# Macaron block on one core: small weights turned by TensorE, gates of the first and last pass spread by TensorE, loads and instruction orders of both ends changed

**Profiler page.** How to read it: one execution, slowest core, us unless ns; L and a number is a source line. 1 busy time by engine, 2 the same in 40 slices (tenths; PEclk the granted TensorE clock), 3 DMA queues, 4 the chain that set the end, 5 groups by cost and what they waited for, 6 DMA issues and landing times.

```text
span 1583.1 us, 40702 instructions
## 1 busy us (share of the span) xinstructions
PE 1479.5 (93%) x13632; PEld 1333.7 (84%) x13632; DVE 1179.6 (75%) x4771; ACT 1128.6 (71%) x3400; POOL 779.8 (49%) x789
## 2 busy tenths in 40 slices
...
GB/s 116 64 164 106 174 111 177 121 125 137 122 172 95 192 110 138 129 124 161 121 181 102 155 128 116 157 124 180 95 176 121 126 138 107 173 82 161 82 20 67
DMA packets 269957, 203.86 MB, mean 129 GB/s; under 512 B 154379, under 2 KB 224421, under 8 KB 269749
## 3 DMA queue, kind: packets, MB, share of 16 engines
...
## 4 chain that ended last, share of the span: by engine, by line
PE 85%; DVE 5%; issue 3%; SPq 2%; DMA 2%; POOL 1%; ACT 1%; ACTq 0%; POOLq 0%; DVEq 0%
PE gb L937 12%; PE gb L939 11%; PE gb L938 11%; PE yb L937 9%; PE yb L939 8%; PE yb L938 8%; PE ptb L1000 7%; PE sb_ L991 6%; PE cxb L1019 4%; PE gb L1029 2%; PE gb L1041 2%; PE gb L1039 2%; PE gb L947 1%; SPq L479 1%; PE yb L1073 1%
## 5 line engine op out<-in xcount | busy, mean ns | idle before, releaser
L563 POOL TENSOR_TENSOR gl<-ag,gh 128x512 fp32r<-128x512 f32 x288 | 379.9, 1320 | 240.3 <-ACT gh L661 239.7
L546 POOL TENSOR_TENSOR pr<-pr,rinv 128x512 f32<-128x512 f32 x256 | 272.2, 1064 | 300.2 <-DVE rinv L822 298.3
L617 ACT ACTIVATE pr<-pr,mx 128x128 f32<-128x128 f32 x1024 | 397.5, 395 | 9.7 <-DVE mx L814 7.0
L937 PE MATMUL yb<-w2h,gh 128*128 128x256 f32 x1152 | 336.8, 292 | 12.4 <-POOL gl L563 12.3
L938 PE MATMUL yb<-w2h,gl 128*128 128x256 f32 x1152 | 324.0, 281 | 0.0
L939 PE MATMUL yb<-w2l,gh 128*128 128x256 f32 x1152 | 324.0, 281 | 0.0
L669 ACT ACTIVATE tt<-gb,b1half 128x512 f32<-128x512 f32 x288 | 195.4, 683 | 153.3 <-PE gb L939 147.7
L814 DVE CUSTOM_DVE_ANT_0 pr<-sb_,mask 128x128 f32<-128x128 f32 x1024 | 235.2, 285 | 53.8 <-issue 34.5
L881 DVE SCALAR_TENSOR_TENSOR ag<-gb,b,gate 128x512 f32<-128x512 f32 x256 | 188.2, 744 | 83.0 <-ACT tt L669 63.2
L661 ACT ACTIVATE gh<-ag 128x512 fp32r<-128x512 f32 x288 | 180.7, 628 | 95.1 <-DVE ag L887 66.8
L937 PE MATMUL gb<-xh,w1h 128*128 128x512 f32 x576 | 243.4, 423 | 2.6 <-DVE ag L881 2.0
...
## 6 DMA issues: line engine op xcount, KB each, us to landing
gate<-gates_pair SPq DMA_DIRECT2D x256, 256.0 KB, 3.7
ks<-qk_dram SPq DMA_DIRECT2D x256, 128.0 KB, 3.0
qs<-qk_dram SPq DMA_DIRECT2D x512, 64.0 KB, 2.6
...
```

The source lines that it names most:

```text
L546: nc.gpsimd.tensor_tensor(pr[:, k], pr[:, k], rinv[:, k, :].unsqueeze(2).to_broadcast([P, NP, P]), ALU.mult).then_inc(a_pn, 1)
L563: nc.gpsimd.tensor_tensor(gl[:, k, :], ag[:, k, :], gh[:, k, :].bitcast(F32), ALU.subtract).then_inc(f_gl, 1)
L617: nc.scalar.activation(pr[:, k, r, :], pr[:, k, r, :], ACT.Exp, bias=mx[:, k, r:r + 1], scale=-1.0, accum_out=rsum[:, k, r:r + 1]).then_in ...
L937: nc.tensor.matmul(dst, ah, bh, start=start, stop=False, **kw)
```

**Old kernel.**

| | before |
|---|---|
| measured time, median of 3 | 1589.93 us (1588.89 to 1590.38) |
| profiled execution | 1584.86 us, span 1583.1 us |
| TensorE (PE) busy | 1479.5 us, 93% |
| VectorE (DVE) busy | 1179.6 us, 75% |
| ScalarE (ACT) busy | 1128.6 us, 71% |
| GpSimd (POOL) busy | 779.8 us, 49% |
| load of one batch of x, 512 KB, from issue to landing | 4.1 us (median) |
| read-back of one gate row to all partitions, 256 KB | 3.7 us (median) |

**Computes.**

```python
x = x + 0.5 * ffn(layernorm(x))
x = x + attention(layernorm(x))        # 16 heads of 16, causal window of 64
x = x + 0.5 * ffn(layernorm(x))

def ffn(X):                            # E = 8 experts, K = 2, h = 128
    shared = silu(X @ sW1 + sb1) @ sW2 + sb2
    activation = sqrt(softplus(X @ routing_W.T + expert_bias))
    combine = the two largest activations of a token, zero elsewhere
    hdn = silu(X @ rW1[e] + rb1[e])
    return shared + sum over e of combine[:, e] * (hdn[e] @ rW2[e] + rb2[e])
```

**Modification.**

- Routing weights and first-layer biases are loaded by rows and transposed by TensorE (step Wt) into PSUM, instead of being loaded element by element.
- The large expert weights are split in two halves (1r and 1t, 2r and 2t), staged in other buffers, and the loads are issued in another order; the clearing of `qs` and `va` goes from VectorE to GpSimd.
- In pass p of batch 0 and pass q of batch 15 the gates are not sent through DRAM. For each expert TensorE multiplies a selecting column, broadcast to 128 columns, with the transposed gates (B0 to B7), into the attention's PSUM banks, and ScalarE copies the result to `gate` (K0 to K7).
- The lists of steps at both ends and in the middle are ordered anew.

```diff
 HEAD = {
     "PE": """
-pX0=0 pX1=0 pL=0 pH0=0 pC=0 pY0=0 pH1=0 pH2=0 pH3=0 pH4=0 pH5=0 pY1=0 pH6=0 pY2=0 pH7=0 pY3=0 pH8=0 pY4=0
-pX0=1 pY5=0 pX1=1 pY6=0 pL=1 pY7=0 pH0=1 pY8=0 pC=1 pY0=1 aX0=0 aX1=0 pH1=1 Q00=0 Q01=0 V0=0 V1=0 Q10=0
...
+Wt=0 pX0=0 pX1=0 pL=0 pH0=0 pH1=0 pH2=0 pC=0 pB0=0 pB1=0 pB2=0 pH3=0 pB3=0 pB4=0 pY0=0 pH4=0 pB5=0 pB6=0
+pY1=0 pH5=0 pB7=0 pH6=0 pY2=0 pY3=0 pH7=0 pH8=0 pY4=0 pY5=0 pX0=1 pX1=1 pY6=0 pY7=0 pL=1 pH0=1 pY8=0 pY0=1
+aX0=0 aX1=0 pC=1 Q00=0 Q01=0 V0=0 pH1=1 pH2=1 Q10=0 Q11=0 V1=0 pY1=1 pY2=1 pH3=1 pH4=1 pH5=1 pH6=1 pY3=1
+S0=0 pY4=1 S1=0 pY5=1 S2=0 pY6=1 S3=0 P0=0 pH7=1 P1=0 S4=0 pH8=1 pX0=2 S5=0 P2=0 U1=0 pX1=2 S6=0 P3=0 S7=0
...
     "ACT": """
-Whrw=0 pN2=0 Wh1s=0 Wh2s=0 pxh0=0 pxh1=0 Wh2r=0 Wh1r=0 Whvo=0 Whqk=0 pt0=0 pen=0 pgh0=0 pcr=0 pct=0 pN2=1
-pt1=0 pt2=0 pgh1=0 pt3=0 pt4=0 pgh2=0 pt5=0 pgh3=0 pt6=0 pgh4=0 pgh5=0 pt7=0 pt8=0 pgh6=0 pxh0=1 pgh7=0
...
+Whrw=0 Wh1s=0 pN2=0 pxh0=0 pxh1=0 Wh1r=0 Wh1t=0 Wh2r=0 Wh2s=0 pt0=0 pen=0 Wh2t=0 pt1=0 pct=0 pgh0=0 pK0=0
+pt2=0 pK1=0 pK2=0 pgh1=0 pt3=0 pK3=0 pK4=0 Whvo=0 pgh2=0 Whqk=0 pK5=0 pK6=0 pgh3=0 pt4=0 pt5=0 pK7=0 pgh4=0
+pt6=0 pgh5=0 pN2=1 pt7=0 pt8=0 pgh6=0 pgh7=0 pxh0=1 pxh1=1 pgh8=0 pt0=1 pen=1 pgh0=1 aN2=0 axh0=0 axh1=0
...
     "DVE": """
-Wlrw=0 pN1=0 pN1=1 Wl1s=0 Wl2s=0 pxl0=0 pxl1=0 Wb=0 Wl2r=0 pLr=0 Wlvo=0 pLq=0 pR1=0 Wl1r=0 pa0=0 pR2=0 pg0=0
-Wz=0 Wlqk=0 pa1=0 pa2=0 pg1=0 pg2=0 pa3=0 pg3=0 pa4=0 pg4=0 pa5=0 pg5=0 pa6=0 pg6=0 pa7=0 pg7=0 pxl0=1 pa8=0
...
+pN1=0 Wlrw=0 Wl1s=0 pxl0=0 pxl1=0 Wl1r=0 pLr=0 pLq=0 pR1=0 Wl2r=0 Wl2s=0 pR2=0 pa0=0 Wl1t=0 pg0=0 pa1=0
+pg1=0 pa2=0 Wl2t=0 pg2=0 pa3=0 Wb=0 pg3=0 Wlvo=0 Wlqk=0 pa4=0 pN1=1 pg4=0 pa5=0 pg5=0 pa6=0 pg6=0 pa7=0
+pg7=0 pa8=0 pxl0=1 pg8=0 pxl1=1 pLr=1 pLq=1 pT=0 pa0=1 aN1=0 pg0=1 pR1=1 pN1=2 pR2=1 axl0=0 axl1=0 ql00=0
...
     "SP": """
-LX=0 LX=1 LW2r=0 LW2s=0 LWvo=0 LW1s=0 LWqk=0 LW1r=0 LWb2=0 pG1=0 psp0=0 psp1=0 psp2=0 psp3=0 psp4=0 psp5=0
-psp6=0 psp7=0 LX=2 pG1=1 psp0=1 psp1=1 psp2=1 psp3=1 psp4=1 QW0=0 VS=0 ST00=0 QW1=0 ST01=0 psp5=1 psp6=1
...
+LX=0 LW1s=0 LW1r=0 LW2s=0 LW2r=0 LX=1 LWb2=0 LWvo=0 LWqk=0 LX=2 pG1=1 psp0=1 psp1=1 psp2=1 psp3=1 QW0=0
+psp4=1 psp5=1 ST00=0 ST01=0 QW1=0 VS=0 psp6=1 psp7=1 ST10=0 ST11=0 LX=3 pG1=2 psp0=2 psp1=2 psp2=2 psp3=2
...
 TAIL = {
     "PE": """
...
-qY2=14 qY3=14 P14=15 qH7=14 qY4=14 qY5=14 qH8=14 P15=15 qY6=14 qY7=14 U13=15 U15=15 qY8=14 O0=15 O1=15
-qX0=15 qX1=15 qL=15 qH0=15 qY0=15 qC=15 qH1=15 qH2=15 qH3=15 qH4=15 qH5=15 qY1=15 qH6=15 qY2=15 qH7=15
-qY3=15 qH8=15 qY4=15 qY5=15 qY6=15 qY7=15 qY8=15
...
+qH6=14 qH7=14 qY3=14 qY4=14 P14=15 qH8=14 qY5=14 qY6=14 P15=15 U13=15 qY7=14 qY8=14 U15=15 O0=15 O1=15
+qX0=15 qX1=15 qL=15 qH0=15 qY0=15 qC=15 qH1=15 qH2=15 qH3=15 qB0=15 qB1=15 qB2=15 qB3=15 qH4=15 qH5=15
+qB4=15 qB5=15 qY1=15 qH6=15 qH7=15 qY2=15 qY3=15 qH8=15 qB6=15 qY4=15 qY5=15 qB7=15 qY6=15 qY7=15 qY8=15
...
-        b2f = pt[:, 0, 0:D]
+        b2f = pr[:, 0, 0:2, :].rearrange("p r k -> p (r k)")
+        small = x2.rearrange("p t d -> p (t d)")[0:NE, 0:KC * P + HID]
...
+        raw2 = pt[:, :, :].rearrange("p k l -> p (k l)")
+        turned = sb_[:, :, :].rearrange("p r k -> p (r k)")
...
+            if k in ("1r", "1t"):
+                e = 1 if k == "1r" else 1 + E // 2
+                return (p1[:, e:e + E // 2].rearrange("p e k m -> p (e k m)"),
+                        raw[:, (e - 1) * KC * P:(e - 1 + E // 2) * KC * P])
...
+            if k in ("2r", "2t"):
+                e = 1 if k == "2r" else 1 + E // 2
+                return (p2[:, e:e + E // 2].rearrange("p e d -> p (e d)"),
+                        raw2[:, (e - 1) * D:(e - 1 + E // 2) * D])
...
+        by_pe = {("p", 0), ("q", B - 1)}
+
+        def ns(s, b):
+
+            return sum(x not in by_pe for x in passes[:nth(s, b)])
...
+            apart_ |= {(x + k, b) for x, b in by_pe for k in ["G1", "cr"] + ["sp%d" % m for m in range(E)]}
...
+        def spread_to(m):
+
+            return sb_[:, :, :].rearrange("p r k -> p (r k)") if m % 2 == 0 else ptb[:]
...
+                if s == "Wz":
+                    nc.gpsimd.memset(qs[:].bitcast(F32), 0.0).then_inc(w_zero, 1)
+                    pool.wait_ge(w_lo, max(lo_done("1r"), lo_done("1t")))
+                    nc.gpsimd.memset(va[:], 0.0).then_inc(w_zero, 1)
...
-            for c in range(KC):
-                act.dma_start(rwf[:, c, :], routing_w[:, c * P:(c + 1) * P].rearrange("e p -> p e"),
-                              allow_slow_non_contiguous=True).then_inc(w_in[0], 16)
...
+            act.dma_start(small[0:E, 0:KC * P], routing_w).then_inc(w_small, 16)
+            act.dma_start(small[0:1, KC * P:], sb1.rearrange("(a p) -> a p", a=1)).then_inc(w_small, 16)
+            act.dma_start(small[1:NE, KC * P:], rb1).then_inc(w_small, 16)
...
-            act.dma_start(b1[:, 0:1], sb1.rearrange("(p a) -> p a", a=1)).then_inc(w_b1, 16)
-            act.dma_start(b1[:, 1:NE], rb1.rearrange("e p -> p e"), allow_slow_non_contiguous=True).then_inc(w_b1, 16)
...
+                        act.wait_ge(w_smt, 1)
+                        nc.scalar.activation(rw[:, :, 0:E], turned[:, 0:KC * E].rearrange("p (k e) -> p k e", k=KC),
+                                             ACT.Copy).then_inc(w_hi, 1)
...
+                elif s[1] == "K":
+                    n, m = nth(s, b), int(s[2])
+                    act.wait_ge(f_gpe, E * (s[0] == "q") + m + 1)
+                    wait(act, f_a, NE * (n - 1) + m + 6 if m < 4 else NE * n + m - 2)
+                    nc.scalar.activation(gate[:, m % 4, :], spread_to(m), ACT.Copy).then_inc(f_gk, 1)
...
+                        if (s[0], b) in by_pe:
+                            dve.wait_ge(f_gk, E * (s[0] == "q") + e)
+                        else:
+                            dve.wait_ge(f_gate[m], 32 * ns(s, b) + 16 * ((e - 1) // 4) + 16)
...
+                if s == "Wt":
+                    pe.wait_ge(w_small, 48)
+                    for c in range(KC):
+                        nc.tensor.transpose(turned[:, c * E:(c + 1) * E], small[0:E, c * P:(c + 1) * P], ident[0:E, 0:E])
+                    nc.tensor.transpose(turned[:, KC * E:KC * E + NE], small[:, KC * P:], ident[0:NE, 0:NE]) \
+                        .then_inc(w_smt, 1)
...
+                elif s[1] == "B":
+
+                    n, m = nth(s, b), int(s[2])
+                    if m == 0:
+                        pe.wait_ge(w_sel, 1)
+                        pe.wait_ge(f_cth, n + 1)
+                    if m > 1:
+                        pe.wait_ge(f_gk, E * (s[0] == "q") + m - 1)
+                    nc.tensor.matmul(spread_to(m), sel[:, m:m + 1].to_broadcast([P, P]), cft[:], start=True, stop=True) \
+                        .then_inc(f_gpe, 1)
...
```

More of the change, by code:

```diff
@@ new lines @@
+qg0-6 ri8-5 mx10-5 ri9-5 pT-4 aN1-4 mx11-5 qa1-6 qg1-6 ri10-5 qa2-6 pxl0-3 qg2-6 mx12-5 pxl1-3 ctl0-5 qa3-6
+axl0-4 qg3-6 qa4-6 ri11-5 qg4-6 ri12-5 axl1-4 pLr-3 pLq-3 ql00-4 ql01-4 pR1-3 qa5-6 qg5-6 mx13-5 pR2-3
+mx14-5 ri13-5 qa6-6 ql10-4 qg6-6 mx15-5 vl0-4 ri14-5 ri15-5 qa7-6 qg7-6 qa8-6 qg8-6 pa0-3 ql11-4 pg0-3 mx0-4
+qT-6 mx1-4 ri0-4 ctl1-5 mx2-4 ri1-4 vl1-4 ri2-4 aR0-5 mx3-4 pa1-3 pg1-3 aR1-5 ri3-4 mx4-4 qN1-5 pa2-3 ri4-4
+pg2-3 pa3-3 pN1-2 pg3-3 mx5-4 pa4-3 pg4-3 ri5-4 mx6-4 pa5-3 qxl0-5
@@ new lines @@
+qL=0 S3=1 pH6=2 P1=1 pH7=2 S4=1 P2=1 pH8=2 U1=1 qH0=0 S5=1 P3=1 pY4=2 U3=1 S6=1 pY5=2 P4=1 S7=1 pY6=2 P5=1
+pY7=2 qC=0 U5=1 S8=1 P6=1 S9=1 P7=1 pY8=2 U7=1 qH1=0 qH2=0 qH3=0 pX0=3 qY0=0 pX1=3 P8=1 S10=1 qY1=0 S11=1
+aX0=2 aX1=2 pL=3 S12=1 qY2=0 Q00=2 Q01=2 qY3=0 P9=1 qH4=0 P10=1 U9=1 S13=1 qH5=0 qH6=0 P11=1 Q10=2 S14=1
+qH7=0 P12=1 U11=1 S15=1 qY4=0 V0=2 P13=1 qH8=0 P14=1 Q11=2 qY5=0 P15=1 qY6=0 pH0=3 qY7=0 S0=2 qY8=0 pC=3
+U13=1 U15=1 S1=2 V1=2 pY0=3 S2=2 P0=2 O0=1 S3=2 pH1=3 P1=2 O1=1 S4=2 pH2=3 pH3=3 S5=2 pH4=3 pY1=3 pH5=3 P2=2
@@ L71 @@
[L71 to L75, removed]
@@ new lines @@
+ex5=1 pgh6=2 pt8=2 qt0=0 pgh7=2 ex6=1 ph4=1 ph5=1 ex7=1 qcr=0 pgh8=2 qct=0 ph6=1 qgh0=0 ex8=1 ph7=1 ex9=1
+pN2=3 qt1=0 cth0=1 qt2=0 pxh0=3 qt3=0 qgh1=0 aN2=2 pxh1=3 ex10=1 qgh2=0 ph8=1 axh0=2 axh1=2 qgh3=0 ex11=1
+pen=3 qh00=2 qh01=2 ph9=1 qt4=0 ex12=1 ph10=1 ex13=1 qt5=0 qt6=0 qgh4=0 ph11=1 qh10=2 qgh5=0 qt7=0 ex14=1
+ph12=1 ex15=1 qgh6=0 vh0=2 ph13=1 qt8=0 ph14=1 qh11=2 qgh7=0 ph15=1 qgh8=0 pt0=3 pgh0=3 ex0=2 pcr=3 cth1=1
+pct=3 ex1=2 vh1=2 ph0=2 ex2=2 pt1=3 ph1=2 ex3=2 pgh1=3 pt2=3 ex4=2 pt3=3 pgh2=3 pt4=3 qN2=1 ph2=2 pt5=3
@@ new lines @@
+mx7=0 ri6=0 pxl1=2 ri7=0 pLr=2 mx8=0 pLq=2 pR1=2 pT=1 mx9=0 ri8=0 aN1=1 mx10=0 ri9=0 pa0=2 ctl0=0 pg0=2
+mx11=0 ri10=0 pR2=2 mx12=0 ri11=0 axl0=1 mx13=0 axl1=1 ri12=0 mx14=0 ri13=0 ri14=0 mx15=0 ql00=1 ql01=1
+ri15=0 pa1=2 vl0=1 pg1=2 ql10=1 ql11=1 pa2=2 ctl1=0 pg2=2 pa3=2 aR0=0 pg3=2 aR1=0 qN1=0 vl1=1 pN1=3 mx0=1
+pa4=2 pa5=2 pg4=2 pg5=2 mx1=1 ri0=1 qxl0=0 qxl1=0 mx2=1 ri1=1 qLr=0 ri2=1 mx3=1 qLq=0 pa6=2 ri3=1 mx4=1
+qR1=0 mx5=1 ri4=1 pg6=2 pa7=2 pg7=2 ri5=1 mx6=1 qR2=0 mx7=1 ri6=1 pa8=2 qa0=0 pg8=2 qg0=0 ri7=1 mx8=1 mx9=1
@@ L90 @@
```

(70 more changed lines are left out.)

285 lines of the change are left out of this document (133 added, 152 removed).

**Forecast.** The prediction took TensorE to bound the middle, leaving its idle time, slow clock and extra work at the ends. Its terms, 10 + 4 - 4 + 2 + 1 = 13 us gained, gave 1577 us, range 1568 to 1586.

**Outcome.** Change in run time: -1.1%.

The changed kernel takes 1572.3 us (1570.35 to 1575.44, 4 runs) against 1590.16 us for the kernel before (1588.89 to 1591.15, 4 runs). The ratio is 0.989, 95% interval 0.9872 to 0.9908: by the ratio about 17.5 us faster. The profiled executions are 14.6 us apart (spans 1583.1 and 1568.5 us).

The account below looks back on a forecast made before the run.

Parts of the forecast that it names:

- 12 us for the start: First batches: gains of 10, 4 and 2 us from earlier products and fewer stalls, less 4 us for the sixteen spreading products.
- The earlier start of TensorE, 10 us: Start of the kernel: statistics at 5.5 us and TensorE at 11.5 instead of 21.27 us, about 10 us gained.
- Two more products ahead of the transpose, 4 us: First pass: two more first-layer products before the gates' transpose, arriving some 12 us earlier, fill 4 of 8.73 us idle.
- Fewer stalls in the second and third batches, 2 us: Second and third batches: fewer stalls were to gain 2 us.
- The spread costs 4 us: Gates of first and last pass: sixteen spreading products were to cost TensorE about 4 us.
- The end, 1 us: Last pass: the 3.27 us gate transfer disappears, but eight more copies and products eat into it; 1 us gained.
- The middle: Between the two ends: bound by TensorE, so only its idle time, slow clock and extra end work could move the time.
- the strongest way to the other side: New orders stall the middle, or ScalarE holds behind the large first-layer load: about 1594 us; chance of slower 0.05.

**Why the prediction had the sum and missed the parts.**

**The main cause.** The change is about 17.5 us faster because both ends stall TensorE less, by time in about equal parts: the new start by itself, loads, lists and first spread together, takes 1581.49 us (ratio 0.9953, 0.9933 to 0.9974), about 7.5 us off; the new lists of the end by themselves take 1581.49 us (0.9956, 0.9942 to 0.9970), about 7.0 us off; together, with the repeated order of before, 1574.0 us (0.9906, 0.9884 to 0.9928). In the profiles TensorE is idle 81.4 instead of 103.6 us of the span: 12.2 us less in the first 60 us (busy 38.96 instead of 26.74), 4.1 less from the attention statistics of the last batch to the transposes of its last pass (15.0 instead of 19.1, at a granted clock of 0.92 instead of 0.90), 5.0 less in between and 0.9 less in the last pass; 7.6 us of that go into more busy time. The two ends sum to 14.5 us by time; the rest, about 3 us, is the repeated order or chance, and the times don't settle it. The prediction had 12 us for the start (10 + 4 - 4 + 2) and 1 us for the end. That its 13 us came close to 17.5 was luck: one part was too large and the other far too small.

**The earlier start of TensorE, 10 us: right as an event, wrong as a gain.** TensorE's transposes begin 9.85 us sooner (11.42 against 21.27 us). But with the new loads alone, under the old lists, they began 10.15 us sooner and the kernel gained only 3.8 us (0.9976, 0.9962 to 0.9991). The step that failed is that a sooner start of the first product is passed on whole. With the loads alone TensorE waited 10.15 us for the gates' transpose (8.73 before), which came 7.2 us sooner; then it waited 3.35 us for GpSimd, which was clearing two buffers (3.53 and 1.80 us) that VectorE had cleared before, and part of the following products ran at the half clock (0.74 granted from 53.5 to 60 us). The first pass ended 1.4 us sooner. So part of what was lost there is a cost of the moved clearing; no run has the new loads without it.

**Two more products ahead of the transpose, 4 us: right as a wait.** The transpose comes 11.2 us sooner, where the prediction had 12, and the wait at it fell from 8.73 to 3.60 us, that is by 5.1. No run moved these two products alone. With the new lists and loads, gates still through DRAM, the first pass ends 5.0 us sooner (70.15 us) instead of 1.4, and with the spread 8.2.

**Fewer stalls in the second and third batches, 2 us: wrong in sign in the trace.** The changed kernel is 8.2 us ahead when the first pass ends (66.88 against 75.12 us), 3.2 us ahead when the second ends (134.76 against 137.99) and 2.4 us ahead when the fourth ends (260.66 against 263.06). The 5.0 us of the second pass were taken back by TensorE's clock: between 120 and 135 us it was granted 0.58 of full speed (the two levels are 2.4 and 1.2 GHz), although it was busy without a pause, after 2.74 idle of the 9 us from 112 on; before, it was idle 0.47 of these 9 us and the 15 us ran at 1.00. The Trainium skill says in "TensorE: Matmul & The Clock Gate", Part 1, that the clock is gated between these two levels by how busy the engine has been recently; the traces agree as to direction, with 0.58 after the idle stretch. Over the second pass TensorE's idle time hardly differs, 11.8 against 11.2 us; its mean granted clock is 0.85 against 0.95. With the first pass's gates sent through DRAM, and the same lists otherwise, the second pass takes 64.26 instead of 67.88 us with the same 11.8 us idle, at 0.89. So here the loss is clock, and not new waits.

**The spread costs 4 us: neither cost nor gain can be seen.** With the first pass's gates sent through DRAM as before, the kernel took 1572.72 us (ratio 0.9894), and with the last pass's 1570.80 us (0.9886), against 1572.3 (0.989). In the first pass the spread does end the pass 3.3 us sooner (66.88 against 70.15 us), and by 134 us that is gone, to the lower clock. In the last pass it replaces a 2.0 us wait by products. The remark of the prediction that the end's spread is eaten by its own work holds.

**The end, 1 us: the term that failed most.** The prediction looked at the last pass only, and there little came, as it said: from its transposes to the end of the span the change takes 52.5 us, before 53.3, and two other kernels with the same spread take 54.0 and 54.1. What it passed over was that the new lists cover the last six batches, and above all the last attention, which has ever less other work beside it. By time the new lists alone are worth 7.0 us (4.8 to 9.2). From the attention statistics of the last batch to the transposes of its last pass the old lists take 121.2 to 126.0 us in three traces, the new ones 118.6 to 120.5 in five, on average 3.9 us less; where the other 3 us come from is not shown. TensorE's wait for VectorE's masked maxima falls there from 4.2 to 5.1 us to 1.0 to 1.9. One move can be followed to its wait: with the old lists TensorE runs the last second-layer step of batch 14 only after both remaining value products of batch 15's attention, with the new ones ahead of the second of them. The store of batch 14 thus landed before the change only after the attention's output was done, and VectorE, which must reuse that buffer, began at 1522.69 us, 1.5 us after TensorE had ended at 1521.2. With the new lists it begins at 1508.82, before TensorE has ended at 1509.5. VectorE's residual addition, before and then in the change:

```profile
1522.69 1.29 DVE L802 TENSOR_TENSOR xres<-gb,xres 128x512 f32<-128x512 f32 x2 [2.91 <-DMA out_dram<-xres]
```

```profile
1508.82 1.39 DVE L907 TENSOR_TENSOR xres<-gb,xres 128x512 f32<-128x512 f32 x2 [2.40 <-DMA out_dram<-xres]
```

TensorE's idle time ahead of the last pass falls from 8.61 to 6.54 us; it is 8.6 to 8.8 in the three traces with the old lists and 6.5 in the five with the new. The prediction saw only the 3.27 us read-back of the gates at this end, because that was the piece that stood in the chain as a transfer; the five waits of about 1 us for the masked maxima ahead of it, 5.1 us together, and the 8.61 us ahead of the last pass it left out.

**The middle.** It was taken as bound by TensorE and untouched. In the traces a batch of the repeated part takes 91.0 us before and 90.1 after; with the old repeated order put back it takes 90.9. All three traces with the new order have 90.1 to 90.3, all five with the old 90.9 to 91.0, so the middle was not untouched. What of it reaches the end is open: by time the kernel with the old order put back is 1574.0 us against 1572.3, with intervals that overlap. Neither half of the strongest way to the other side came: the middle did not stall, and ScalarE, which was to hold behind the large first-layer load, copies it at 13.93 us without a wait.
